# Expert tiles of 256 rows in place of 128 in the last stage of a graph layer

**Trace summary.** The page is one execution under the profiler, slowest core; times in us unless marked ns, Lnnn a source line. Parts: engine busy times, 40 slices in busy tenths (PEclk is TensorE's granted clock), DMA queues, the critical chain, the costliest instruction groups (busy, mean ns, idle before and its releaser), DMA issues.

```text
span 2343.3 us, 43283 instructions
## 1 busy us (share of the span) xinstructions
PE 1930.4 (82%) x11471; PEld 1505.6 (64%) x11471; DVE 1649.2 (70%) x4135; ACT 687.6 (29%) x2860; POOL 1465.6 (63%) x1188
## 2 busy tenths in 40 slices
PE   6999699678888888888888888888867778899991
PEld 5555688556666666666666656666644458788881
DVE  6997699977777767777666766776756656445564
ACT  2444688531111111111111111111102344444550
POOL 5000556677888888888888788888780153744366
PEclk9999555579899999998898988889998789999996
DMA  8887888544445544445544444445557754545464
GB/s 216 260 256 226 280 284 295 160 126 121 123 123 132 154 124 124 123 125 146 138 123 122 124 123 122 122 123 138 138 124 182 171 154 113 154 136 145 138 171 124
DMA packets 308206, 368.12 MB, mean 157 GB/s; under 512 B 118624, under 2 KB 261707, under 8 KB 304982
## 3 DMA queue, kind: packets, MB, share of 16 engines
q1 hardware_dynamic: 165292, 223.65, 32.0%
q0 software_dynamic: 135840, 136.92, 24.4%
q10 hardware_dynamic: 6975, 6.40, 0.9%
HBM read 279.68 MB, written 85.98 MB: 156 GB/s over the span
## 4 chain that ended last, share of the span: by engine, by line
PE 40%; issue 13%; DVE 11%; DMA 7%; DVEq 4%; POOL 3%; SPq 2%; ACT 1%; ACTq 0%; POOLq 0%
PE bank L677 39%; DMA wexp<-func_rows,a_src 5%; DVE acc L1823 4%; DVEq L1580 2%; POOL wexp L641 2%; DVE onehot L1810 1%; DMA g_all<-sorted_d 1%; SPq L369 1%; POOL g_all L664 1%; PE bank L1026 1%; DVE work L1596 1%; DVEq L1823 1%; DVE work L1599 1%; DMA work<-mix_rows 0%; PE bank L849 0%
## 5 line engine op out<-in xcount | busy, mean ns | idle before, releaser
L641 POOL DMA_INDIRECT wexp<-func_rows,a_src x850 | 1060.9, 1248 | 263.4 <-issue 193.7
L677 PE MATMUL bank<-wexp,onehot 125*125 125x257 f32 x1700 | 557.2, 432 | 215.6 <-DVE acc L1823 156.1
L1823 DVE TENSOR_TENSOR acc<-bank,acc 125x257 f32 x850 | 355.7, 419 | 381.0 <-PE bank L677 244.4
L677 PEld LDWEIGHTS bank<-wexp,onehot 125*125 125x125 f32 x1700 | 316.8, 206 | 391.9 <-issue 298.2
L1810 DVE TENSOR_SCALAR onehot<-iota_r,a_rel,a_hi 125x125 f32<-125x125 f32 x850 | 320.7, 380 | 0.1
L609 POOL TENSOR_TENSOR work<-iota_h,a_hi 125x500 f32<-125x500 f32 x85 | 109.2, 1286 | 246.9 <-PE bank L714 165.4
L677 PE MATMUL bank<-g_all 128*128 128x128 f32 x1840 | 230.0, 278 | 15.4 <-issue 6.1
L654 POOL DMA_INDIRECT sorted_d<-acc,work x100 | 122.4, 1224 | 180.9 <-DVE acc L1967 98.0
L677 PEld LDWEIGHTS bank<-g_all 128*128 128x128 f32 x1840 | 217.8, 194 | 19.0 <-ACT g_all L1301 7.4
L664 POOL DMA_INDIRECT g_all<-y_d,work x100 | 131.0, 1310 | 139.2 <-DVE g_all L2137 77.8
L677 PE MATMUL bank<-w_s,work 128*125 128x256 f32 x800 | 216.2, 419 | 0.0
(11 more groups left out here) (275 smaller groups left out, 2817.4 us busy)
## 6 DMA issues: line engine op xcount, KB each, us to landing
wexp<-lr_d SPq DMA_DIRECT2D x85, 625.0 KB
wexp<-in_attr SPq DMA_DIRECT2D x25, 896.0 KB
sorted_d<-spare SPq DMA_DIRECT2D x72, 256.0 KB, 4.8
g_all<-sorted_d SPq DMA_DIRECT2D x115, 128.0 KB
y_d<-g_all SPq DMA_DIRECT2D x115, 128.0 KB, 3.1
wexp<-func_rows,a_src POOLq DMA_INDIRECT x850, 4.0
work<-xn_rows SPq DMA_DIRECT2D x38, 224.0 KB
xnT_d<-work SPq DMA_DIRECT2D x25, 250.0 KB, 4.4
```

What stands on the lines that cost most here:

```text
L641: pool.indirect_dma_start(ring[:, z, 0:D], None, func_rows, bass.IndirectOffsetOnAxis(ap=a_src[:, n // CS, n % CS:n % CS + 1], axis=0)).th ...
L677: return pe.matmul(o, l, r, start=first, stop=last_, **kw)
L1823: v.tensor_tensor(to, bank[3 + z % 2][0:R, 0:D + 1], to, ALU.add).then_inc(s("summed"), 1)
```

**Starting point.**

- median of 3 runs: 2349.81 us (2349.37 to 2350.4)
- the profiled execution's own time: 2345.32 us
- its span: 2343.3 us
- mean granted TensorE clock: 0.879 of full speed
- busy, TensorE / VectorE / ScalarE / GpSimd: 1930.4 / 1649.2 / 687.6 / 1465.6 us
- first turn of a tile, last bias addition of a tile: 1921.3 us, 2298.0 us

**Computes.**

```python
rh = relu(features @ router_w1 + router_b1)
expert_logits = softmax(rh @ router_w2 + router_b2)
top_w, top_i = top_k(expert_logits, 2)          # two of six experts for each node
routing_weights = softmax(top_w)
h1 = relu(einsum('bsd,edh->bseh', features, expert_w1) + expert_b1)
h2 = relu(einsum('bseh,ehf->bsef', h1, expert_w2) + expert_b2)
expert_out = einsum('bsef,efo->bseo', h2, expert_w3) + expert_b3
combined = sum(take_along_axis(expert_out, top_i) * routing_weights)
x = x + combined                                 # all widths are 256
```

**Change tried.** T goes from 128 to 256 and BACK from 6 to 3. BACK is the number of tiles of a part that pass before the first sums of the part before. An assertion goes that held the sums to at most one block behind each tile; `after_tile` spreads them over the part's tiles as before, now with up to two behind one.

```diff
-T = 128
+T = 256
 JT = T // 128
-BACK = 6
+BACK = 3
 IDS = 8
 PARTS = (9, 10, 6)
 ROUTE0 = (None, 0, 11)
...
         def last_blocks():
             return blocks_of_part(len(PARTS) - 1)
 
-        assert all(TILES[p] - BACK >= 2 * PARTS[p - 1] for p in range(1, len(PARTS)))
```

**Outcome.** Slower: a run takes 0.79% more time than it did.

In the first set of runs the changed kernel took 2362.22 us (median of 7, 2356.94 to 2367.84) against 2345.92 us before (7 runs, 2334.15 to 2350.4, the three of the first table among them): a ratio of 1.0079, 95% interval 1.0062 to 1.0097. It is slower in both; how much, 9 or 16 us, depends on the set, as the two intervals don't meet.

What follows compares the result with a forecast made beforehand. The prediction took the experts' tile stage to be limited by TensorE's columns: +34 us columns, -18 us gaps, +12 us new wait, +2 us start and end, in sum +30 us, 2380 us, range 2359 to 2395.

Steps and rivals of the forecast that it cites:

- TensorE sets the pace, by columns: Last stage, the experts' tiles: limited by columns on TensorE; a tile of 256 rows costs 5.60 us, of 128 rows 2.87.
- 34 us of added columns: Experts' tiles on TensorE: 65 tiles of 256 rows take 364 us against 330 us for 115 of 128 rows.
- 47 us of gaps: Experts' tile stage, 376.7 us before: start, routing pieces, tile loads and end; longer tiles give back 18 us.
- a longer start and end: Start and end of the experts' tile stage: 2 us added.
- the fewer weight copies and the fewer register loads: Experts' tile stage, weight copies on VectorE: both said to be off the path that TensorE sets.
- One new wait, 12 us, for part 1's sends: TensorE at part 1's start, tile 23 instead of 41: GpSimd's 40 sends, 60 us from tile 9, add 12 us.
- The sum: Whole kernel: +34 - 18 + 12 + 2 = +30 us, giving 2380 us.
- The strongest way named for ending not slower: Tile stage: gaps shrink to about 13 us, sends in time, 2350 us; chances: within 0.2% 0.06, faster 0.05.

**Why the prediction was right in direction and range, and off in its terms.**

The main cause of the measured outcome: with tiles of 256 rows the first tile of part 1, the second of the three parts, is wanted before GpSimd's 40 transfers of that part's rows to their slots (its sends) are through. TensorE stood idle for 13.9 us, was granted 0.65 of its clock in the 8.6 us behind it, and stopped again for 3.3 us at the first sums. With the same tiles and the routing tables made sooner (their pieces two behind a tile) the kernel took 2343.5 us against 2364.7 us on the same chip, and the original kernel 2355.4 us there. Without the late sends the change makes the kernel 0.6% faster (0.4% in another set of runs); with them it is 0.4% (in another set 0.8%) slower. Those 21 us exceed the whole loss of 9 to 16 us.

Point by point, as the prediction put it:

- TensorE sets the pace, by columns: right. Tiles of 256 rows follow each other after 5.62 us, against the 5.60 us worked out from the products of the kernel before (24 at 0.215 us and four transposes). With the late sends removed, five tiles fewer took 26.7 us less. The Trainium skill, in "TensorE: Matmul & The Clock Gate", section "Back-to-back issue gap", gives N / 2.4 + 2.5 ns between isolated products, and in "FP8 and Floating Point Precision", section "TensorE Precision Notes", four passes for true float32. Two passes for each of the two records would be 111.7 ns at 128 columns by that and 218.3 ns at 256, an estimate from those pages; the traces show 112 and 216 ns.
- 34 us of added columns: right, 35.2 us by the measured pace (65 x 5.62 less 115 x 2.87). With tiles of 128 rows, padded to the same 16640 rows, the kernel took 51 us more than the original one, 57 in the stage; 43 of that are columns at 2.87 us a tile, and the other 14 stay unexplained.
- Of 47 us of gaps 18 come back, less 2 us for a longer start and end: too small, and in part for another reason than the one given. With the stops set aside the gaps fell from 46.6 to 9.5 us, which is 37 us back and not 16. The prediction named the routing pieces and the loads of tiles as what longer tiles hide, and put the fewer weight copies and the fewer register loads off the path, at nothing. The loads were right: nine waits of TensorE for them, 8.0 us of idle time, are gone. But 19.4 us of the original kernel's idle time, in 17 gaps, lie at the first tile of each group of eight, where VectorE, ScalarE and TensorE read the next eight expert numbers into registers; at tile 24 VectorE's weight copy came 3.14 us late for it and TensorE waited 2.43 us. 13.1 us of them come behind the last routing piece. With tiles of 256 rows, and 10 groups in place of 16, 1.1 us of them are left. That these reads are the cause is read from the place of the gaps; no run changed them alone.
- One new wait, 12 us, for part 1's sends: the place and the cause were right, the term too small. From the first send's issue to the landed load it took 68.8 us, against 54.9 us of tiles that TensorE still had, and 3.58 us of that are a pause of GpSimd ahead of the last send that was not foreseen. The wait was 13.86 us; the work of one tile behind it took 8.59 us instead of 5.62. From one turn to the next but one that is 17.0 us lost. The sum left out what the clock is behind such idle time.
- The second stop, VectorE waiting 4.62 us for the first gathered rows behind the late sends of part 2, was not in the prediction. It cost 6.55 us. It reached TensorE through VectorE's weight copy, at the first tile of a group of eight. With the first sums three tiles later the stop was gone and the kernel still took 2362.1 us, since the sums then delayed the end.
- The sum: 30 us was forecast. The stage grew by 21.7 us, since 21 us too little was given back for gaps, 12 us too little charged for stops, and 1 us too little for columns. The two large misses have opposite signs, so that the forecast came this near is in part luck. The medians differ by only 9 to 16 us, a third to a half of the forecast, and lie near the lower end of the range 2359 to 2395 us (2362.2 and 2364.7).
- The strongest way named for ending not slower, gaps of 13 us and the sends in time: this is what the changed kernel with its routing tables made sooner shows, 9.7 us of gaps and no stop. Its first half held in the changed kernel too; the second failed.

The clock behind a stop: in the 8.59 us after the 13.86 us of idle time the profile's granted clock is 0.65 on average, a mixture of the levels of 1.2 and 2.4 GHz, and 16 products took 6.12 us where they otherwise take 3.62. The Trainium skill, in "TensorE: Matmul & The Clock Gate", section "HAM oscillation — how this bites in real kernels", says that a wait of TensorE for a transfer can drop its clock, so that the next stretch of products begins slow; by this rule the stop costs more than its idle time, and the trace agrees, with 2.97 us more.

**What to carry to other kernels.**

When tiles get larger, count again in time what was placed by the number of tiles. Sends that began behind tile 9 had 32 tiles to finish (of 41 in the part) and now have 14 (of 23). They also begin 27 us later (1991.5 against 1964.9 us), as ten tiles last longer, and they take as long as before on another engine, 64 us there and 62 here from the first's issue to the last's. Padding counted in columns was a cost here wherever it was tried, but in a pipeline whose gaps come once in so many tiles, fewer and longer tiles can pay it back in full: here 35 us of columns for 37 us of gaps. Look for such gaps by their period: work that an engine does once every eight tiles, as the gaps at the register loads suggest here, can be on the path. Judge the worth of a tile size with waits like the late sends removed.

**What the runs showed that was not expected.**

- GpSimd pauses ahead of the 40th and last send of part 1, in the kernel before (4.06 us), the changed one (3.58 us), and the one with its routing tables made sooner (3.54 us), where it otherwise issues one send 0.3 us after the other's end. What it waits for there, no run shows. In the changed kernel the pause lies on the path, since tile 23's load waits for that very send: 62.1 us pass from the first send's issue to the last's (1991.48 to 2053.57), and 65.9 us to the last one's landing.
- A stop of 3.29 us cost twice its length: the 16 products behind it took 6.72 us instead of 3.62, and the granted clock over that tile was 0.63. In the kernel before a stop of 2.24 us (at 2063.92 us) was followed by 16 products in 2.94 us instead of 1.95, while stops of 2.43 and 2.13 us were not.
- The kernel before moved by 8 to 9 us between sets of runs (2345.9, 2354.3, 2355.4 us), while the changed kernel moved by 2.5 us. Differences below that are to be read within a set.
